# Graph layer with layer norm: sort products ahead of flag groups, weights from another queue, offsets read earlier, eleven fix tiles behind the last pair

### What does this kernel compute?

```python
# x (50000, 256); src, dst, edge_type (12500,), dst sorted; weight (8, 256, 256)
hx = einsum('ni,rio->rno', x, weight)
agg = segment_sum(hx[edge_type, src], dst, num_segments=50000)
y = x + sqrt(0.5) * agg + h_bias + sqrt(0.5) * (x @ loop_weight)
out = (y - mean(y)) / sqrt(var(y) + 1e-5)        # over the 256 features
```

### What does the change do?

The sort product of a step is issued ahead of its flag group, and the flag groups 11, 12 and 13 move to steps 12, 14 and 16. Main weights, bias and the first block are loaded from ScalarE's queue. PE reads the two weight offsets of a message pair at the end of the slot ahead of it. Eleven fix tiles in place of seven stand behind the last pair, while the tile from which gathers wait for all blocks stays 92. GpSimd reads the repair flag ahead of its last waits.

```diff
-TAIL = 7
+TAIL = 11
+LAST = 7
@@ gnn_layernorm_kernel
-    EARLY = (FT - TAIL) // 4 * 4
+    EARLY = (FT - LAST) // 4 * 4
@@ startup
             for k in range(-1, GROUPS + 4):
-                if 0 <= k < GROUPS:
-                    step_f(k)
                 if 2 <= k < GROUPS + 2:
                     step_s(k - 2)
+                for group in range(GROUPS):
+                    if k == group + max(0, group - 10):
+                        step_f(group)
                 for m in raw_pairs(k - late):
                     step_m(m)
@@ sync
-            sp.dma_start(w_main[:, :].rearrange("p (k n) -> p k n", k=KT), loop_weight.rearrange("(k p) n -> p k n", p=P)).then_inc(loop_in, 16)
-            sp.dma_start(bias_b[:, :], bias.partition_broadcast(P)).then_inc(bias_in, 16)
-            for b in range(BLOCK_RING):
+            for b in range(1, BLOCK_RING):
                 load_block(b)
@@ gpsimd
+            pool.wait_ge(flag_ready, 1)
+            flag = pool.value_load(repair_flag[0:1, 0:1], min_val=0, max_val=1 << 20)
             for n in range(FGROUPS - 4, FGROUPS):
                 pool.wait_ge(fix_scattered[n % 4], fix_gathers(n))
...
-            with pool.If(needs_repair(pool)):
+            with pool.If(flag > 0):
@@ scalar
+            nc.scalar.dma_start(w_main[:, :].rearrange("p (k n) -> p k n", k=KT), loop_weight.rearrange("(k p) n -> p k n", p=P)).then_inc(loop_in, 16)
+            nc.scalar.dma_start(bias_b[:, :], bias.partition_broadcast(P)).then_inc(bias_in, 16)
+            nc.scalar.dma_start(x_in[:, 0, :, :], block_rows(x, 0)).then_inc(x_loaded[0], 16)
             act.wait_ge(pool_consts, 11)
@@ tensor
+            offsets = None
             for s in range(HOLD, len(slots)):
                 kind, n, fs = slots[s]
                 turn(s + 2)
                 if fs:
                     fix(fs[0])
-                offsets = None
-                if kind == "g":
-                    if n == 0:
-                        pe.wait_ge(rel_split, 8)
-                        pe.wait_ge(offsets_ready, 1)
-                    offsets = [pe.value_load(w_offset[0:1, 2 * n + t:2 * n + t + 1], min_val=0, max_val=(R - 1) * KT * D) for t in range(2)]
+                if kind == "g" and n == 0:
+                    pe.wait_ge(rel_split, 8)
                 if kind != "-":
                     multiply(s, offsets)
                 for f in fs[1:]:
                     fix(f)
+                kind_next, n_next, _ = at_slot(s + 1)
+                if kind_next == "g":
+                    if n_next == 0:
+                        pe.wait_ge(offsets_ready, 1)
+                    offsets = [pe.value_load(w_offset[0:1, 2 * n_next + t:2 * n_next + t + 1], min_val=0, max_val=(R - 1) * KT * D) for t in range(2)]
```

### Where does the old version spend its time?

One profiled execution on the slowest core, in us unless ns is written; L12 is line 12 of the kernel. 1 busy time (PEld: TensorE's weight loads), 2 busy tenths in 40 slices (PEclk: granted clock), 3 DMA queues, 4 the chain that ended last, 5 costly groups with the idle time before them and its releaser, 6 DMA issues. The chain is left out here.

```text
span 743.8 us, 15650 instructions
## 1 busy us (share of the span) xinstructions
PE 637.3 (86%) x4510; PEld 567.8 (76%) x4510; DVE 555.1 (75%) x1825; ACT 476.6 (64%) x1140; POOL 507.3 (68%) x496
## 2 busy tenths in 40 slices
PE   1899686999999999999999999999999999999430
PEld 1767466998888889988999998888888788888210
DVE  4999659666767676655555799999999898898540
ACT  1799724466666767555656567777777767777620
POOL 6999927677777777777774704767666776676273
PEclk9999988999999999999999999999999999999755
DMA  4733134799898887777786698999999999997421
GB/s 141 242 114 114 57 99 148 243 320 317 303 306 279 314 299 254 248 251 216 259 244 208 212 300 277 297 317 323 330 329 319 320 317 342 341 318 241 140 88 42
DMA packets 69953, 182.68 MB, mean 246 GB/s; under 512 B 12730, under 2 KB 28512, under 8 KB 69871
## 3 DMA queue, kind: packets, MB, share of 16 engines
q1 hardware_dynamic: 50287, 134.44, 53.8%
q0 software_dynamic: 19584, 47.23, 20.1%
HBM read 104.98 MB, written 82.97 MB: 253 GB/s over the span
## 5 line engine op out<-in xcount | busy, mean ns | idle before, releaser
L787 DVE TENSOR_TENSOR xt_low<-xt_ps,xt_high 128x512 fp32r<-128x512 f32 x231 | 158.2, 685 | 101.6 <-ACT xt_high L1011 100.1
L1184 PE MATMUL y_ps<-w_high,xt_high 128*128 128x256 f32 x712 | 202.2, 284 | 0.0
L1184 PE MATMUL y_ps<-w_low,xt_high 128*128 128x256 f32 x712 | 201.9, 284 | 0.0
L1184 PE MATMUL y_ps<-w_high,xt_low 128*128 128x256 f32 x712 | 201.8, 283 | 0.0
L1011 ACT ACTIVATE xt_high<-xt_ps 128x512 fp32r<-128x512 f32 x231 | 135.9, 588 | 45.8 <-PE xt_ps L1152 45.6
L595 POOL DMA_INDIRECT out_rows<-y_fix,fix_at x99 | 98.9, 999 | 77.8 <-ACT y_fix L1083 57.3
L1049 ACT ACTIVATE y_out<-y_ps,rstd 128x256 f32<-128x256 f32 x356 | 146.9, 466 | 0.1
L566 POOL DMA_INDIRECT gathered<-in_x,src_at x105 | 110.5, 1053 | 46.8 <-issue 29.6
L1184 PEld LDWEIGHTS y_ps<-w_high,xt_low 128*128 128x128 f32 x712 | 136.3, 191 | 7.9
L573 POOL DMA_INDIRECT message_rows<-message_out,edge_at x105 | 106.3, 1012 | 49.1 <-issue 29.6
L1152 PE MATMUL xt_ps<-ident,x_in 128*128 128x128 f32 (+1 forms) x784 | 119.9, 276 | 20.8 <-DMA x_in<-in_x 16.1
(11 more groups left out here) (166 smaller groups left out, 1051.5 us busy)
## 6 DMA issues: line engine op xcount, KB each, us to landing
x_in<-in_x SPq DMA_DIRECT2D x97, 512.0 KB, 5.3
out_rows<-y_out SPq DMA_DIRECT2D x97, 512.0 KB
message_in<-message_rows SPq DMA_DIRECT2D x99, 128.0 KB, 7.4
keys<-key_table SPq DMA_DIRECT2D x12, 512.0 KB, 7.4
column_of<-out_rows SPq DMA_DIRECT2D x9, 512.0 KB, 6.8
out_rows<-column_of SPq DMA_DIRECT2D x9, 512.0 KB, 3.7
w_rel<-in_L_gnn_weight SPq DMA_DIRECT2D x1, 2048.0 KB, 14.5
gathered<-in_x,src_at POOLq DMA_INDIRECT x105
```

The source lines that it names most:

```text
L787: nc.vector.tensor_tensor(xt_low[:, q % XT_RING, :], xt_ps[q % 2][:, :], xt_high[:, q % XT_RING, :].bitcast(F32), ALU.subtract).then_inc(l ...
L1184: return nc.tensor.matmul(to, xt[:, at_row:at_row + P], w, start=start, stop=stop)
```

### How long did it take before?

| | |
|---|---|
| time, median of 3 runs | 748.49 us (746.54 to 748.69) |
| profiled execution: its time / its span | 746.04 / 743.8 us |
| busy: PE, DVE, ACT, POOL | 637.3, 555.1, 476.6, 507.3 us |
| HBM | 253 GB/s over the span |

### What was expected?

The prediction saw POOL's masks, paced by DVE, PE's issue waits and POOL's issue-bound tail transfers as limits. Gains of 4 + 3 + 2.7 + 1 = 10.7 us, rounded down, gave 738.5 us from 748.49, range 731 to 745.

### Did it help?

The edit saved 2.8% of the run time.

| | before | changed |
|---|---|---|
| time, median of 4 runs | 747.51 us | 726.04 us (723.65 to 727.41) |
| profiled execution: its time / its span | 746.04 / 743.8 us | 727.0 / 725.0 us |
| PE busy, its share of the span | 637.3 us, 86% | 637.4 us, 88% |

The ratio is 0.9721, with a 95% interval of 0.969 to 0.9752: 2.8% faster, 21 us. The median before was 748.49 us when the prediction was made, and a fourth run has joined it since. PE does the same work; only its pauses differ.

What follows compares the result with a forecast made beforehand.

Steps and rivals of the forecast that it cites:

- The step of the prediction that failed: Message stage: of 14.9 us idle put to issue before the first relation product, 3 us gained, part reappearing ahead of transposes.
- the sum of 10.7 us: Whole kernel: 4 us start-up, 3 message stage, 2.7 fix tiles and 1 repair flag, rounded down a little to 738.5 us.
- the start-up's 4 us: Up to the first split product: sorting first builds two sort groups before the last masks; 4 us gained, not 14.
- the tail's 3.7: Tail: 2.7 us from four fix tiles leaving the full stretch, plus 1 us from reading the repair flag earlier.
- the 105 forecast: Start-up: POOL's masks end some 7 us later, near 105 instead of 98.43, because DVE loses idle time.
- four fix tiles of 0.68 us: Tail: four tiles at 0.68 us of PE leave the full stretch, so the last blocks are stored 2.7 us earlier.
- 22 transfers behind the last store: Tail on POOL: 22 issue-bound indirect transfers, 1.3 us apart, stay behind the last store; gathers still wait from tile 92.
- 1 us for the flag: Kernel's end: reading the repair flag before the final waits gives another 1 us.
- The way to slower: Start-up: starved POOL holds PE at flag groups 12 and 13, first split 10 us later, 751.5 us; chance of slower 0.05.

### Why the time fell by 2.8%, and twice as far as predicted

**The main cause is the moved offset reads.** Made a slot ahead of their pair and with nothing else changed, they took the kernel from 745.06 to 731.93 us (ratio 0.9816), 13 to 14 of the 21 us. Put back into the changed kernel alone, they cost 14 us again (739.89 us for 726.04). The traces agree by stage. From the first relation product to main pair 96 it takes 280.4 us in the kernel before and 279.6 to 280.4 in the four others with the reads in their old place, whatever else they change; it takes 268.8 us in the changed kernel and 267.0 with the moved reads alone. The trace also says how. A pair's two offsets are read by PE's sequencer, and its rows in the kernel before, for the line of the read, are (duration in ns, min/median/max)

```profile
L1251 PEldq TENSOR_LOAD <-w_offset x106: 294/413/1147, 128.2 to 413.8; - x106
L1251 PEldq FUSED_REGOPS  x106: 151/151/165, 128.7 to 414.1; - x106
L1251 PEldq SEQ_ASSERT  x106: 18/18/24, 129.0 to 414.3; - x106
```

```profile
400.65 0.60 PE L1152 MATMUL xt_ps<-ident,x_in 128*128 128x128 f32 x4
...
402.41 0.38 PE L1184 MATMUL y_ps<-w_rel_low,xt_high 128*128 x1 [1.16 <-issue]
```

The rows of the two reads of this pair, between 400.0 and 402.2 us:

```profile
L1251 PEldq TENSOR_LOAD <-w_offset x2: 446/680/914, 400.1 to 401.4; - x2
L1251 PEldq SEQ_ASSERT  x2: 18/18/18, 401.3 to 402.1; - x2
```

The reads began at 400.12, when the array had work in hand until 401.25 (the end of the transposes, as the profile models it), and ended at 402.14; the product followed 0.27 us later, at 402.41. Not every pair shows such a gap; ahead of the relation product at 206.89 there is none. There the reads ran from 204.77 to 206.04, and the array was busy with the pair ahead until its transposes at 206.53. This holds throughout: in 22 of the 53 pairs the array ran dry, and in each of them the product started 0.27 to 0.43 us after the end of the second read. Those 22 pauses are the 20.1 us, also the 5.2 of them that the waits put down to VectorE and ScalarE. So a pair's reads are hidden only as long as the array has work in hand when they begin.

That is what the change altered. Work in hand when the reads began was 1.8 us at the median before and 2.4 us after, about 20 products at 0.12 us from one to the next, because between the last point where the sequencer waits for another engine and the reads there are now the products of a whole pair, 12 or more, where there were four transposes. This is in line with the Trainium skill, "TensorE: Matmul & The Clock Gate", the specification table at its head, which gives TensorE a queue of 64 instructions; no run here shows that depth. The reads themselves were also shorter in the changed kernel, 0.31 us at the median for one where it was 0.41, and why is open:

```profile
L1262 PEldq TENSOR_LOAD <-w_offset x106: 296/309/1593, 122.3 to 398.5; - x106
```

They are not free there: 13 pauses of 8.7 us in all still stand right behind a pair's reads. Little of it can be won. A kernel that reads the offsets for the first pair only, and uses those two for all 53, took 732.1 us, where the one that makes all 106 reads a slot ahead took 731.93 us; PE then waited 8.8 us for VectorE's split in their place. In its trace the stretch from the first relation product to main pair 96 took 265.3 us, against 267.0 and 268.8, so 1.7 to 3.5 us may be left.

**The step of the prediction that failed** is the size of that term. It had the row, 20.1 us of idle ahead of the relation products, 14.9 of them put to issue, and it had the place. Then it took 3 us, "part of it will reappear ahead of the next transposes". 5.3 us of waits for issue did reappear there, but 11.6 us were gained in the message stage, and 13 or more by this part alone. A wait for issue on the bounding engine was discounted without a row that spoke for the discount. With 11.6 to 14 in place of 3, the sum of 10.7 us becomes 19 to 22, around the measured 21. That it fits so well is partly luck, since the start-up's 4 us were too high by 3 or more and the tail's 3.7 too low by about 1.

**The start-up was overrated.** The prediction gave 4 us for sorting ahead of the flags; alone, with the loads, it gave 0.7 us in the trace and no measurable time (745.01 us for 745.06). With the whole change except the moved reads the first relation product came 0.8 us earlier, so most of the 2.7 us in the two traces is not the start-up's: it belongs to the reads, which stood directly ahead of that product before, or to the spread. The mechanism was the one it named: GpSimd's masks bound this stretch, and their pace hangs on VectorE. One mask took between 0.59 and 3.50 us in the kernel before. Without the pauses of VectorE the masks ended at 107.1 us in place of 98.4, later than the 105 forecast, and PE stood 9.9 us for them:

```profile
PE y_ps L1223 <- POOL message_in L602: 9.9, 2, 7.4
```

The Trainium skill, "SBUF — State Buffer", section "SBUF: two separate sides", states that VectorE and GpSimd share a pair of ports that one of them locks for a whole instruction, VectorE among others when it reads two inputs from SBUF. The trace agrees: every mask built while VectorE stood took 0.59 to 0.62 us, and the nine of 3.3 us and more all ran beside `TENSOR_TENSOR` instructions of VectorE's sort, which read two inputs. What the forecast left out is the program order on PE. Flag group 12 stood ahead of the last pair and the last sort product: it started at 103.22 us, after a wait for the masks, that sort product at 108.44 and the first split at 111.54. Behind it ScalarE built the columns of group 13 only after the result of the pair ahead of it, so PE waited another 3.3 us for them, until 112.88. The run that shows the masks as the bound: with the start-up parts and two groups of masks (14) moved from GpSimd to VectorE the kernel took 733.2 us, 13 us less than the kernel before, PE no longer waited for a mask, and the first split came at 101.12 instead of 111.83 us. Which of the new order and the earlier loads gave the 0.7 us was not tried, nor were six groups with the old order, so how the 13 us divide between the order and the masks is open. The changed kernel still has the 9.9 us; what the same move would bring there was not tried.

**The tail was right in its mechanism, and partly by luck in its size.** The prediction took 2.7 us from four fix tiles of 0.68 us that leave the full stretch, held that the number of 22 transfers behind the last store stays, and took 1 us for the flag. In the traces the fix stage gave 2.7 us, the way from the last pair to the last scatter another 1.0, which the sum did not have, and the flag 0.8: from the end of the last scatter to the end of the span it was 743.8 - 732.60 = 11.2 us, and is 725.0 - 714.63 = 10.4 us. All three kernels that read the flag early need 0.8 us less there than the five that do not. Alone the tail parts took 740.0 us for 745.06, 5 us less. The 2.7 us did not come about as summed: three of the four tiles, not all, had stood ahead of the last pair's first product (88 tiles are there now, 91 before), and a tile took 0.51 us of PE in that stretch, the 0.68 being a mean with overlap in it. That is 1.5 us, and where the rest comes from is open. The first gather behind all stores moved from 704.26 to 686.17, the last scatter from 731.62 to 713.64, both by 18 us, so the chain on GpSimd moved as a whole. The added tiles ran where PE waited for the stores.

**The way to slower**, a starved GpSimd that delays the first split by 10 us, did half of what it said: the masks were late by 8.7 us, but of the flag groups 12 and 13 only the first stood ahead of the last sort product, and the first split still came 0.95 us earlier.

The parts add: the ratios of the moved reads, the start-up parts and the tail parts, each alone, give 0.9816 x 0.999 x 0.9937 = 0.974, inside the interval of the whole change, 0.969 to 0.9752.

### What carries over to other kernels?

Idle time of the bounding engine that the profile puts to issue is a real term: look up what its sequencer does there (here two register reads, 1.2 to 2.7 us for a pair) and count it in full, unless a row shows another wait under it. The releaser that a wait names can mislead: set the end of the sequencer's work beside the start of the product. A read whose result is known early goes right behind the longest run of work already handed to the array, not between a short piece of work and its use. When two engines compete, taking a pause from one slows the other, so a reordering that only removes pauses can give nothing until the slow one's work is cut as well.

### What did the runs show of the hardware?

- A register read of one word by PE's sequencer took 0.29 us at least and 0.41 at the median (1.15 at most), with 0.17 us of register work behind it. Two in a row kept the sequencer for 1.23 us at least, and the array started its next product 0.27 us after them at the earliest.
- The products that take their address from a register started 0.12 us apart at the median, like those of a main pair; only the second came 0.2 us after the first. The sequencer's address rows, of 46 and 32 ns at the median, four of each for a pair, cost no more time than that.
- One and the same GpSimd instruction on 128x128 f16 took from 0.59 to 3.50 us in this program, depending on what VectorE did, and 0.59 to 0.62 us whenever VectorE stood. VectorE's own took 0.24 to 0.36 us.
